# Odd tiles scatter-add into a second array that is merged in one transfer

### What does this kernel compute?

```python
h = x + attention(layernorm(x))
t = rmsnorm(layernorm(h), scale)
top_vals, top_idx = top_k(t @ gate_w.T + gate_b, 4)
route = softmax(top_vals)
...
up = einsum('nh,ech->nec', t, mlp1_w) + mlp1_b
a = swiglu(up)
y = einsum('nec,ehc->neh', a, mlp2_w) + mlp2_b
out = layernorm(h) + einsum('neh,ne->nh', y, comb) + h
```

### What does the change do?

Tiles with an odd number up to 37 scatter-add to a new array `odd_rows`, which is filled with zeros early. The threshold of every tile up to 38 is capped, so that it waits for the tile two before it at most and no longer for the one just before; from tile 39 on the thresholds are as before. After tile 37 has landed, SyncE reads `odd_rows` back into on-chip memory (in the place of `h`). Ahead of the scatter of tile 41 GpSimd waits for tile 40 to land and for the read-back, adds the array to the output in one accumulating transfer of 128 x 1440 floats, and waits for its landing. The thresholds are loaded into registers for eight tiles at a time instead of one by one.

```diff
+LAST_ODD = 37
+MERGE = 41
+FLAT = TOKENS * H // 128
...
+        odd_rows = nc.dram_tensor("odd_rows", (TOKENS, H), F32).ap()
...
-        h = sb("h", [TT, TILES, H])
+        h_all = sb("h_all", [128, TILES * H])
+        h = h_all[0:TT, :].rearrange("p (i n) -> p i n", i=TILES)
+        odd_sum = h_all[:, 0:FLAT]
...
+        limit = sb("limit", [1, MT])
...
+        def flat(rows):
+            return rows.rearrange("t n -> (t n)").rearrange("(p n) -> p n", n=FLAT)
...
         @block.sync
...
+            sp.wait_ge(s_zero, 1)
+            sp.dma_start(flat(odd_rows), xg_all[:, 0:FLAT]).then_inc(s_odd0, 16)
             for i in range(TILES):
                 sp.wait_ge(s_t, i + 1)
...
                 sp.wait_ge(s_put[j % YS], 16 * (j // YS + 1))
                 sp.sem_inc(s_landed, 1)
+                if j == LAST_ODD:
+                    sp.dma_start(odd_sum, flat(odd_rows)).then_inc(s_odd, 16)
...
         @block.gpsimd
...
+            after = {}
+
             def scatter(m):
 
-                after = pool.value_load(owner[0:1, MT + m:MT + m + 1], min_val=1, max_val=MT + 1)
+                if m % EXPERTS_EACH == 0:
+                    c = min(EXPERTS_EACH, MT - m)
+                    for n, a in enumerate(nc.values_load_multi_w_load_instructions(
+                            owner[0:1, MT + m:MT + m + c], engines=[g.engine], min_val=1, max_val=MT + 1)[1]):
+                        after[m + n] = a
+                if m == MERGE:
+
+                    pool.wait_ge(s_odd, 16)
+                    pool.wait_ge(s_landed, MERGE + 1)
+                    g.dma_start(flat(out_rows), odd_sum, accum_op=ALU.add).then_inc(s_merged, 16)
+                    pool.wait_ge(s_merged, 16)
                 pool.wait_ge(s_yc, m + 1)
-                pool.wait_ge(s_landed, after)
-                g.indirect_dma_start(out=out_rows,
+                pool.wait_ge(s_landed, after[m])
+                g.indirect_dma_start(out=odd_rows if m % 2 and m <= LAST_ODD else out_rows,
...
             pool.wait_ge(s_trow, 16 * (2 * TILES + 1))
+            pool.wait_ge(s_odd0, 16)
             for m in range(GETS):
                 gather(m)
...
         @block.vector
...
+            d.memset(xg_all[:, 0:FLAT], 0.0).then_inc(s_zero, 1)
...
+            d.memset(limit[:, LAST_ODD + 2:MT], float(MT + 1))
+            d.tensor_scalar(limit[:, 0:LAST_ODD + 2], int_sb[0:1, 0, 0:LAST_ODD + 2], 1.0, None, ALU.max)
...
-            d.tensor_scalar(owner[:, MT:2 * MT], ps_first, 1.0, None, ALU.add).then_inc(s_owner, 1)
+            d.scalar_tensor_tensor(out=owner[:, MT:2 * MT], in0=ps_first, scalar=1.0, in1=limit[:, :],
+                                   op0=ALU.add, op1=ALU.min).then_inc(s_owner, 1)
```

More of the change, by code:

```diff
@@ L314, in audio_tower_kernel @@
         s_landed = sem("s_landed")
+        s_zero = sem("s_zero")
+        s_odd0 = sem("s_odd0")
+        s_odd = sem("s_odd")
+        s_merged = sem("s_merged")
         s_xT = sem("s_xT")
```

### What does the profiler show before the change?

How to read it: one execution, slowest core, us unless ns; L and a number is a source line. 1 busy time by engine, 2 the same in 40 slices (tenths; PEclk the granted TensorE clock), 3 DMA queues, 4 the chain that set the end, 5 groups by cost and what they waited for, 6 DMA issues and landing times.

```text
span 282.9 us, 6113 instructions
## 1 busy us (share of the span) xinstructions
PE 244.0 (86%) x1950; PEld 226.0 (80%) x1950; DVE 164.2 (58%) x575; ACT 114.3 (40%) x201; POOL 159.7 (56%) x169
## 2 busy tenths in 40 slices
PE   4737999999865789899999999999999999999600
PEld 3736999999853469799999999999999999999400
DVE  1220046666788941677777777777777777778400
ACT  0100112222420760565555555656555565662300
POOL 4001012544667977156778668686776766826282
PEclk9995699999975555999999999999999999999955
DMA  7999999999210017123344334342233334422100
GB/s 258 277 305 340 306 355 287 387 245 351 51 36 20 9 46 216 42 37 59 57 72 76 52 60 76 57 76 53 51 60 59 58 59 63 61 24 28 11 0 0
DMA packets 22984, 33.08 MB, mean 117 GB/s; under 512 B 7234, under 2 KB 15930, under 8 KB 22954
## 3 DMA queue, kind: packets, MB, share of 16 engines
q1 hardware_dynamic: 12654, 21.47, 24.9%
q0 software_dynamic: 8640, 9.24, 19.2%
q10 hardware_dynamic: 1660, 1.98, 2.4%
HBM read 27.93 MB, written 6.21 MB: 121 GB/s over the span
## 4 chain that ended last, share of the span: by engine, by line
PE 60%; DMA 14%; issue 8%; POOL 7%; DVE 4%; ACTq 3%; POOLq 3%; ACT 0%; SPq 0%; DVEq 0%
PE bank L1115 18%; PE bank L1142 11%; PE bank L1125 9%; PE bank L914 8%; DMA out<-ln_all,put_row 8%; DMA b_sb<-in_b 5%; PE bank L1100 3%; POOL x_sb L490 3%; PE bank L958 2%; POOL xg_all L494 2%; POOL out L503 2%; PE bank L950 2%; PE bank L926 2%; POOLq L500 1%; PE bank L967 1%
## 5 line engine op out<-in xcount | busy, mean ns | idle before, releaser
L503 POOL DMA_INDIRECT out<-ln_all,put_row x45 | 71.6, 1592 | 37.7 <-ACT ln_all L631 14.3
L1115 PE MATMUL bank<-hn_all,x_sb 128*128 128x128 f32 x540 | 72.3, 285 | 0.0
L1115 PEld LDWEIGHTS bank<-hn_all,x_sb 128*128 128x128 f32 x540 | 67.3, 198 | 2.7
L619 ACT COPY x_sb<-w_sb 128x1158 f32 x45 | 51.8, 1158 | 20.8 <-DVE x_sb L871 19.1
L494 POOL DMA_INDIRECT xg_all<-t_rows,get_row x45 | 45.4, 1009 | 22.3 <-issue 10.7
L1142 PE MATMUL bank<-w_sb,tokw 128*128 x270 | 52.7, 331 | 2.8 <-ACT ln_all L631 1.6
L864 DVE TENSOR_SCALAR x_sb<-bank,x_sb 128x128 f32<-128x128 f32 x135 | 38.9, 344 | 23.3 <-PE bank L1125 23.3
L1142 PEld LDWEIGHTS bank<-w_sb,tokw 128*128 128x128 f32 x270 | 42.9, 190 | 5.2 <-issue 4.9
L625 ACT ACTIVATE x_sb<-x_sb 128x384 f32<-128x384 f32 x45 | 23.5, 523 | 40.8 <-DVE x_sb L864 40.7
L914 PE MATMUL bank<-tokw,x_sb 128*120 128x192 f32 x176 | 35.3, 364 | 5.0 <-DMA x_sb<-in_x 5.0
L871 DVE TENSOR_SCALAR x_sb<-bank,x_sb 128x128 f32<-128x128 f32 x135 | 38.6, 341 | 0.0
(11 more groups left out here) (147 smaller groups left out, 221.9 us busy)
## 6 DMA issues: line engine op xcount, KB each, us to landing
w_sb<-in_w SPq DMA_DIRECT2D x24, 384.0 KB, 14.8
x_sb<-in_x SPq DMA_DIRECT2D x7, 660.0 KB, 14.6
w_sb<-in_w SPq DMA_DIRECT2D x16, 288.0 KB, 13.4
t_rows<-hn_all SPq DMA_DIRECT2D x8, 90.0 KB, 1.8
xg_all<-t_rows,get_row POOLq DMA_INDIRECT x45, 3.1
out<-h SPq DMA_DIRECT2D x1, 720.0 KB, 5.6
out<-ln_all,put_row POOLq DMA_INDIRECT x45, 3.5
tokw<-in_tok_w ACTq DMA_DIRECT2D x1, 480.0 KB, 5.2
```

What stands on the lines that cost most here:

```text
L503: g.indirect_dma_start(out=out_rows, out_offset=bass.IndirectOffsetOnAxis(ap=put_row[:, m:m + 1], axis=0), in_=ysb[m % YS], in_offset=None ...
L619: a.copy(stage[j % STAGES], w_sb[:, bass.ds(number[j] * WE, STAGE)]).then_inc(s_stage, 1)
L1115: t.matmul(outs[p][:, m * SLOTS:(m + 1) * SLOTS], w[:, p * I + m * 128:p * I + (m + 1) * 128], xT[j % XTS][:, 0, :], start=(m == 0), stop= ...
```

### How long did it take before?

| | us |
|---|---|
| median of 3 runs (lowest to highest) | 284.17 (283.96 to 285.68) |
| profiled execution, its own time | 284.67 |
| span of the profiled execution | 282.9 |
| TensorE matmul busy | 244.0 (86%) |
| VectorE busy | 164.2 (58%) |
| GpSimd busy | 159.7 (56%) |
| 45 scatters (L503), GpSimd busy | 71.6, mean 1592 ns |
| idle before the scatters | 37.7 |
| 45 gathers (L494), GpSimd busy | 45.4, mean 1009 ns |

### What was expected?

TensorE paces until its last products, then the scatter chain: scatter 38 at 251.8, merge from 264.5 for 8 us, scatter 44 at 278.4, end 7.1 later at 285.5, plus 1.3: 286.8 us, range 283.2 to 291.0.

### What happened to the run time?

The kernel now needs 0.81% more time.

| | before | after | ratio, 95% interval |
|---|---|---|---|
| first comparison, median us | 284.93 | 286.99 | 1.0081 (1.0053 to 1.0109) |
| second comparison, median us | 284.73 | 286.85 | 1.0091 (1.0056 to 1.0126) |

The change costs about 2 us, 0.8 to 0.9%. The first profiled execution of the changed kernel took 294.73 us because its input loads ran late (the first tile's result came at 127.66 us, before at 120.01), so the rows of after come from a second profile of the same kernel, of an execution of 286.31 us. (The thresholds are loaded for four tiles at a time, not for eight as the description above says.)

What follows compares the result with a forecast made beforehand.

Steps and rivals of the forecast that it cites:

- the backlog of nearly 8 us: Scatter queue behind the expert loop: with the order freed, scatter 38 issues at about 251.8 instead of 259.67, nearly 8 us earlier.
- tiles 39 and 40 keep their order: Scatters after tile 38: each still waits for the landing before it, issuing at 255.8 and 260.5, against 268.38 for tile 40.
- the merge costs about 8 us: Before scatter 41: the 720 KB transfer starts at about 264.5, takes an estimated 8 us; tile 41 issues at about 272.8.
- the read-back lies in an idle stretch: Read of the second array into on-chip memory: said to lie in an idle stretch, with no time added.
- the two steps around tile 40: Scatter 39 to scatter 40, taken as 4.72 us, and scatter 40 to the merge, 3.99 us for the landing.
- the zero fill costs nothing: Early filling of the second array with zeros: said to lie in an idle stretch, with no time added.
- the bulk loads of thresholds: Loads of thresholds into registers: said only to replace single loads, with no time added.

### Why was the prediction right?

The prediction was 286.8 us, slightly slower; the kernel took 286.99 (284.93 before, ratio 1.0081, interval 1.0053 to 1.0109). **The main cause:** the change frees the scatters from the order between experts, and pays that back with a merge that stands on the same chain. With the old order put back and all else kept, the kernel took 293.55 us, against 286.85 for the changed kernel on the same chip: the freed order brings 6.70 us. With the merge left out it took 278.22 us: the merge and its waits cost 8.63 us. The difference of the two is 1.9 us, the measured loss on the same chip 2.1 us. Measured from the lower 284.17 us of the first three runs, the forecast was a rise of 2.6 us; the outcome of 0.8 to 0.9% lies within 1%, which had a chance of 0.40, against 0.45 for slower by over 1%.

The prediction was a sum along the chain from the result of tile 38 to the end of the span. Term by term, in us:

| step | before | predicted | measured after |
|---|---|---|---|
| result of tile 38 to its scatter | 8.15 | 0.3 | 0.77 |
| scatter 38 to scatter 39 | 3.99 | 4.0 | 6.39 |
| scatter 39 to scatter 40 | 4.72 | 4.7 | 4.09 |
| scatter 40 to the merge | none | 4.0 | 3.60 |
| merge to scatter 41 (before: scatter 40 to 41) | 1.86 | 8.3 | 7.06 |
| scatter 41 to scatter 44 | 5.58 | 5.6 | 5.61 |
| scatter 44 to the end | 7.08 | 7.1 | 6.84 |
| sum | 31.4 | 34.0 | 34.4 |

- **That the backlog of nearly 8 us goes away was right.** Scatter 38 issued 8.15 us after its result before and 0.77 us after it now.
- **That tiles 39 and 40 keep their order was right**, and with it that the merge can't start before tile 40 has landed. This order by itself costs little of the gain: with it kept and the merge left out, the kernel took 6.5 us less than before the change (278.22 against 284.73). What took the gain is the merge.
- **That the merge costs about 8 us and holds four scatters behind it was right in kind and too high in size.** The transfer landed 6.28 us after issue, and tile 41 issued 7.06 us behind it, against the 8.3 that the sum had. The plain store of the same 720 KB took 5.6 us in the same execution, so this transfer took 0.7 us more; in two other kernels it took 6.60 and 7.61 us. What of this is the adding, what the issue by GpSimd and what the other layout (the store writes rows of 192 floats, the merge 1440 floats in a piece) was not separated. The Trainium skill's page "DMA: Bandwidth & Descriptors", section "Anatomy of one DMA — SWDGE (gpsimd) path", fits a transfer issued by GpSimd with 2.0 us plus bytes over 436 GB/s; for these 737,280 bytes that makes an estimate of 3.7 us. The trace disagrees for this accumulating one, with 6.28 us, and the measurement decides.
- **That the read-back lies in an idle stretch was wrong.** It is issued at 252.06, 1.05 us after the scatter of tile 38, and the landing of that scatter is what tile 39 waits for: 6.39 us from scatter to scatter, against 4.27 us when the read-back was left out. The prediction gave no reason for this and put the read-back at nothing. In the trace no engine waits for the read-back itself, but it fills the DMA engines that carry the scatter: their share is 0.86, 0.91 and 0.80 in three successive microseconds behind the scatter. The Trainium skill's page "DMA: Bandwidth & Descriptors", section "Queues, rings and completion order", says that a DMA engine alternates between its queues by the packet. The landing that came 2.1 us later agrees with that, but no run here tells it from another way of sharing.
- **Two errors cancelled.** The read-back's 2.4 us too little (4.0 for 6.39) stand against 1.2 us too much for the merge and 1.0 us too much in the two steps around tile 40. Outside this chain two more errors cancelled in part: the result of tile 38 came at 250.24 in the trace after instead of the assumed 251.5, and the time of that execution lies 1.7 us above its span, where the prediction added 1.3 us. The closeness of the total is partly luck; the direction isn't, as the runs with the old order put back and with the merge left out show.
- **That the zero fill costs nothing was right.** The result of the first tile came at 118.85 to 120.28 us in four traces with the fill, at 120.01 before.
- **That the bulk loads of thresholds do no more than replace single ones was right.** With the old order and the bulk loads, scatters 38 to 40 issued at 259.90, 264.02 and 268.43, where they had issued at 259.67, 263.66 and 268.38 before the change.

What stays open: with the read-back left out the time fell by only 0.9 us (285.95), since the merge then held tile 41 for 8.39 us instead of 7.06. In that trace the last bytes of the merge came late, at a DMA share of 0.06 for a microsecond; the cause is not shown.

### What carries over to other kernels?

When work is split over two targets to free it from an order, put the transfer that joins them into the same sum as the gain: here 6.7 us of freed order stood against 8.6 us of joining, because the join (the merge) had to wait for a late landing and stood ahead of the last scatters. A transfer that is needed only much later isn't free if it starts while a small one, whose landing others wait for, is under way; look at the DMA share in the microseconds after its issue. And ask of a releaser named in a row whether its engine had long been done, since the wait may have had another condition.

### What did the hardware show unexpectedly?

- An accumulating transfer of 720 KB to memory, issued by GpSimd, landed in 6.28 us (6.60 with the old order put back, 7.61 with the read-back left out), against 5.6 us for the plain store of the same size issued by SyncE: 0.7 to 2.0 us more. How much of that is the adding was not separated from the issuing engine and the layout.
- A read of 720 KB on SyncE's queue, 4.3 us to landing, stretched the way from one scatter to the next by 2.1 us (6.39 against 4.27), and the scatter's landing from 3.2 to 5.4 us where it is listed.
